# A pre-LN transformer layer with a sentence-routed FFN: another order of work in the last sample's FFN

### Which function is being tuned?

```python
def layer(x, ...):                       # x: (32, 2048, 1024) f32
    x = x + attention(layernorm(x), W_qkv, W_o)      # 16 heads, causal, RoPE
    return x + ffn(layernorm(x), ...)

def ffn(x, ln_g, ln_b, bn_g, bn_b, bn_mean, bn_var, Wr, br, W_down, b_down, W_up, b_up):
    z = (x - mean(x)) * rsqrt(var(x) + EPS) * ln_g + ln_b
    z_sent = mean(z, axis=1)                         # one vector per sample
    z_bn = (z_sent - bn_mean) * rsqrt(bn_var + EPS) * bn_g + bn_b
    probs = softmax(z_bn @ Wr + br)                  # 8 experts
    idx = argmax(probs); gate = probs[idx]
    h = relu(z @ W_down[idx] + b_down[idx])          # (2048, 64)
    y = h @ W_up[idx] + b_up[idx]                    # (2048, 1024)
    return y * gate
```

### What does the change do?

In the last sample alone, VectorE instead of GpSimd adds tiles 14 and 15 into acc. The mean's matmuls write bank 6 instead of bank 4 and go ahead of tile 15's transposes. In every sample the gather of the up rows counts on a semaphore of its own, and the bias matmuls and the scaling of the down rows wait only for the gather of the down rows. In the last sample again, H blocks 0 to 3 go to banks 0 to 3; blocks 0 and 1 run ahead of the Y tiles, block 2 after Y tile 3 and block 3 after Y tile 7. A Y tile takes a pair of banks, 4 and 5 or 6 and 7, and one 1024-wide addition.

```diff
--- before.py
+++ after.py
@@ -328,6 +328,7 @@
     s_xs = [sem(f"xs_ld{i}") for i in range(2)]
     s_ss = [sem(f"xs_st{i}") for i in range(2)]
     s_su = [sem(f"xu_st{i}") for i in range(8)]
+    s_gau = sem("gather_up_ld")
     s_fin, s_ga, s_gb = (sem(n) for n in ("last_st", "bn_scale", "bn_affine"))
     s_bn, s_st1, s_ln1, s_rs1, s_u1, s_tr, s_u1T, s_vmm, s_vev = (
         sem(n) for n in ("bn_a", "stats1", "ln1", "rstd1", "u1", "tr", "u1T", "vmm", "vev"))
@@ -372,6 +373,9 @@
             return s_ss[t - 12], 16 * (s + 1)
         return (s_su[t - 8], 16 * (2 * s + 2)) if t < 12 else (s_sr[t - 14], 16 * (9 * s + 1))
 
+
+    def sum_bank(q):
+        return 4 if q < BC - 1 else 6
 
     def y_loaded(q, t):
         return s_xr[t % 2], 16 * (9 * q + 2 + t // 2)
@@ -563,9 +567,10 @@
         def route_sum(q):
             e.wait_ge(s_c, 16 * NCONST)
             e.wait_ge(s_acc, (q + 1) * NT)
-            e.wait_ge(s_zT, (q + 1) * NT)
+            if q < BC - 1:
+                e.wait_ge(s_zT, (q + 1) * NT)
             for c in range(DC):
-                ins = e.matmul(bank(4)[:, c:c + 1], acc[:, c * 128:(c + 1) * 128],
+                ins = e.matmul(bank(sum_bank(q))[:, c:c + 1], acc[:, c * 128:(c + 1) * 128],
                                ones[:, 0:1], start=True, stop=True, skip_group_check=True)
             ins.then_inc(s_rt, 1)
 
@@ -583,12 +588,34 @@
                      start=True, stop=True).then_inc(s_rt, 1)
 
         def route_bias(q):
-            e.wait_ge(s_gat, 32 * (q + 1))
+            e.wait_ge(s_gat, 16 * (q + 1))
             for c in range(DC):
                 ins = e.matmul(bank(5)[0:HE, 0:1], wdg[:, c * HE:(c + 1) * HE],
                                cols[:, DC + c:DC + c + 1],
                                start=(c == 0), stop=(c == DC - 1))
             ins.then_inc(s_rt, 1)
+
+        def h_last(tb):
+            if tb == 0:
+                e.wait_ge(s_rtd, RT_DVE * BC)
+                e.wait_ge(s_x1, BC * NT)
+                e.wait_ge(s_zT, BC * NT)
+            for c in range(DC):
+                ins = e.matmul(bank(tb)[0:HE, :], wdsel[:, c * HE:(c + 1) * HE],
+                               aT[:, c * S + tb * 512:c * S + tb * 512 + 512],
+                               start=(c == 0), stop=(c == DC - 1))
+            ins.then_inc(s_h, 1)
+
+        def y_last(t):
+            q, b = BC - 1, 4 + 2 * (t % 2)
+            e.wait_ge(s_hev, q * NQB + t // 4 + 1)
+            e.wait_ge(s_sel, 2 * BC)
+            if t >= 2:
+                e.wait_ge(s_yev, 2 * q * NT + 2 * (t - 1))
+            for nb in range(2):
+                e.matmul(bank(b + nb), hT[0:97, t * 128:(t + 1) * 128],
+                         wupsel[0:97, nb * 512:(nb + 1) * 512],
+                         start=True, stop=True).then_inc(s_y, 1)
 
         def hmm(q, tb):
             g = q * NQB + tb
@@ -601,15 +628,6 @@
                                aT[:, c * S + tb * 512:c * S + tb * 512 + 512],
                                start=(c == 0), stop=(c == DC - 1))
             ins.then_inc(s_h, 1)
-
-        def ymm(q, x, b):
-            t, nb = x // 2, x % 2
-            if x == 0:
-                e.wait_ge(s_hev, (q + 1) * NQB)
-                e.wait_ge(s_sel, 2 * (q + 1))
-            e.matmul(bank(b), hT[0:97, t * 128:(t + 1) * 128],
-                     wupsel[0:97, nb * 512:(nb + 1) * 512],
-                     start=True, stop=True).then_inc(s_y, 1)
 
         e.wait_ge(s_id, 16)
         tr(0)
@@ -669,18 +687,20 @@
                 if s + 1 < BC and t == NT - 2:
                     tr((s + 1) * NT)
         q = BC - 1
-        for t in range(13, NT):
-            ztr(q * NT + t)
+        ztr(q * NT + 13)
+        ztr(q * NT + 14)
         route_sum(q)
+        ztr(q * NT + 15)
+        e.wait_ge(s_zT, (q + 1) * NT)
         route_logits(q)
         route_spread(q)
         route_bias(q)
-        for tb in range(NQB):
-            hmm(q, tb)
-        for x in range(2 * NT):
-            if x >= 4:
-                e.wait_ge(s_yev, 32 * q + x - 3)
-            ymm(q, x, 4 + x % 4)
+        h_last(0)
+        h_last(1)
+        for t in range(NT):
+            y_last(t)
+            if t in (3, 7):
+                h_last(t // 4 + 2)
 
     def scalar_program(e):
         e.preload_act_table_set("natural_log_exp_and_others")
@@ -730,7 +750,8 @@
             e.wait_ge(s_h, g + 1)
             if tb == 0:
                 e.wait_ge(s_rtd, RT_DVE * (q + 1))
-            e.activation(hT[0:HE, tb * 512:(tb + 1) * 512], bank(4 + tb % 2)[0:HE, :],
+            b = 4 + tb % 2 if q < BC - 1 else tb
+            e.activation(hT[0:HE, tb * 512:(tb + 1) * 512], bank(b)[0:HE, :],
                          AF.Relu, bias=bdsel[:, 0:1]).then_inc(s_hev, 1)
 
         def bn_scale():
@@ -878,7 +899,7 @@
             b = RT_DVE * q
             e.wait_ge(s_rt, RT_PE * q + 1)
             e.wait_ge(s_gb, 5)
-            e.scalar_tensor_tensor(zbn[:, :], bank(4)[:, 0:DC], 1.0 / S, gA[:, :],
+            e.scalar_tensor_tensor(zbn[:, :], bank(sum_bank(q))[:, 0:DC], 1.0 / S, gA[:, :],
                                    ALU.mult, ALU.mult).then_inc(s_rtd, 1)
             e.wait_ge(s_rtd, b + 1)
             e.tensor_add(zbn[:, :], zbn[:, :], gB[:, :]).then_inc(s_rtd, 1)
@@ -914,10 +935,11 @@
                                    ALU.mult, ALU.add).then_inc(s_rtd, 1)
 
         def select_down(q):
-            e.wait_ge(s_gat, 32 * (q + 1))
+            e.wait_ge(s_gat, 16 * (q + 1))
             e.tensor_mul(wdsel[:, :].rearrange("p (c h) -> p c h", h=HE),
                          wdg[:, :].rearrange("p (c h) -> p c h", h=HE),
                          cols[:, 0:DC].unsqueeze(2).to_broadcast([128, DC, HE]))
+            e.wait_ge(s_gau, 16 * (q + 1))
             e.tensor_scalar(wug[0:65, 0:D], wug[0:65, 0:D], gi[0:65, 0:1], None,
                             ALU.mult).then_inc(s_rtd, 1)
             e.wait_ge(s_rt, RT_PE * q + 4)
@@ -942,6 +964,17 @@
             else:
                 to = x_tile(q, t)
             e.tensor_add(to[:, h], bank(b), to[:, h]).then_inc(s_yev, 1)
+
+        def yadd_last(t):
+            to = x_tile(BC - 1, t)
+            e.wait_ge(s_y, 2 * (BC - 1) * NT + 2 * t + 2)
+            e.tensor_add(to[:, :], bank(4 + 2 * (t % 2), 2), to[:, :]).then_inc(s_yev, 2)
+
+        def accumulate_last(t):
+            n = (BC - 1) * NT + t
+            e.wait_ge(s_t, n + 1)
+            e.wait_ge(s_acc, n)
+            e.tensor_add(acc[:, :], acc[:, :], t32[n % 2][:, :]).then_inc(s_acc, 1)
 
         def bn_affine():
             e.wait_ge(s_c, 16 * NCONST)
@@ -1036,14 +1069,16 @@
                         stats1(n1 + 3)
             norm2(s, NT - 1)
         q = BC - 1
+        accumulate_last(14)
+        accumulate_last(15)
         route_mean(q)
         route_softmax(q)
         route_pick(q)
         route_rows(q)
         select_down(q)
         select_up(q)
-        for x in range(2 * NT):
-            yadd(q, x, 4 + x % 4)
+        for t in range(NT):
+            yadd_last(t)
 
     def gpsimd_program(e):
         def load_wqk(P):
@@ -1104,7 +1139,7 @@
                                  ).then_inc(s_gat, 16)
             e.indirect_dma_start(out=wug[:, :], out_offset=None, in_=wut_d[:, :],
                                  in_offset=bass.IndirectOffsetOnAxis(ap=rid[1][0:65, 0:1], axis=0)
-                                 ).then_inc(s_gat, 16)
+                                 ).then_inc(s_gau, 16)
 
         def clear_hidden(q):
             e.wait_ge(s_acc, (q + 1) * NT)
@@ -1164,7 +1199,7 @@
                 for i, at_it in REST_AT.items():
                     if at_it + 4 == it:
                         normalise(group(s, i))
-            for t in range(NT):
+            for t in range(NT if s + 1 < BC else NT - 2):
                 accumulate(s, t)
                 if s + 1 < BC and t == 1:
                     e.wait_ge(s_s, (s + 1) * NS)
```

### What did one profiled run look like?

One profiled execution on the slowest core, in us unless ns is written; L12 is line 12 of the kernel. 1 busy time (PEld: TensorE's weight loads), 2 busy tenths in 40 slices (PEclk: granted clock), 3 DMA queues, 4 the chain that ended last, 5 costly groups with the idle time before them and its releaser, 6 DMA issues.

```text
span 2120.8 us, 72634 instructions; the slowest of 8 cores (2111.1 to 2120.8 us)
## 1 busy us (share of the span) xinstructions
PE 1960.5 (92%) x26600; PEld 1089.4 (51%) x26600; DVE 1125.5 (53%) x2128; ACT 1354.7 (64%) x1755; POOL 1208.7 (57%) x1300
## 2 busy tenths in 40 slices
PE   6999999999999999979998999997999999999786
PEld 3455555544545555544545555554454555555342
DVE  5544444459544454437854444443975444445384
ACT  2377777756357777775526777776543777777460
POOL 0467777636076777744427777673534677777161
PEclk9999999999999999999999999999999999999895
DMA  9110000368402121157721221217850212211704
GB/s 231 51 23 13 13 13 13 87 144 235 124 22 62 53 74 59 43 149 226 224 71 33 67 66 52 72 42 200 246 178 26 61 52 62 62 52 58 223 1 169
DMA packets 52734, 193.58 MB, mean 91 GB/s; under 512 B 6446, under 2 KB 6574, under 8 KB 52146
## 3 DMA queue, kind: packets, MB, share of 16 engines
q1 hardware_dynamic: 42482, 153.27, 20.4%
q0 software_dynamic: 9920, 35.68, 10.4%
HBM read 163.75 MB, written 58.72 MB: 105 GB/s over the span
## 4 chain that ended last, share of the span: by engine, by line
PE 73%; DVE 11%; issue 6%; DMA 4%; ACT 3%; POOL 2%; DVEq 1%; ACTq 0%; POOLq 0%; SPq 0%
PE ps L457 26%; PE ps L507 19%; PE ps L443 12%; PE ps L408 10%; ACT PT L775 3%; DVE xu L854 2%; PE ps L420 2%; DVE st6b L860 2%; DMA xr<-x_d 2%; DVE st6b L861 2%; PE ps L386 1%; PE ps L600 1%; DMA wvb<-wv 1%; DMA xu<-x 1%; DVE rb L836 1%
## 5 line engine op out<-in xcount | busy, mean ns | idle before, releaser
L775 ACT ACTIVATE PT<-ps 128x1024 bf16<-128x1024 f32 (+3 forms) x1280 | 1094.0, 895 | 335.8 <-PE ps L443 313.0
L457 PE MATMUL ps<-PT,ones_b 64*64 64x512 bf16 (+3 forms) x5120 | 715.5, 353 | 32.7 <-DVE rb L836 25.4
L457 PE MATMUL ps<-PT,vsb 64*64 64x512 bf16 (+3 forms) x5120 | 715.0, 353 | 14.1 <-DVE rb L836 4.2
L507 PE MATMUL ps<-uT,wqkb 64*64 64x512 bf16 x7168 | 478.9, 378 | 6.5 <-DVE t1b L827 5.6
L1064 POOL TENSOR_TENSOR qks<-qks,ropeB_s 128x512 f32<-128x512 f32 x256 | 329.1, 1286 | 207.2 <-DVE t1b L827 207.2
L457 PEld LDWEIGHTS ps<-PT,ones_b 64*64 64x64 bf16 x5120 | 318.1, 104 | 157.5 <-issue 104.4
L457 PEld LDWEIGHTS ps<-PT,vsb 64*64 64x64 bf16 x5120 | 317.7, 104 | 137.3 <-issue 82.3
L1080 POOL TENSOR_SCALAR_AFFINE_SELECT PT<-PT 128x256 bf16<-128x256 bf16 x512 | 205.1, 409 | 218.9 <-ACT PT L775 216.7
L835 DVE COPY nrm<-ps 128x512 f32<-128x512 f32 x128 | 88.5, 692 | 441.0 <-PE ps L457 424.8
L507 PEld LDWEIGHTS ps<-uT,wqkb 64*64 64x64 bf16 x7168 | 231.1, 106 | 139.4 <-issue 46.7
L443 PE MATMUL ps<-qk1q,qk1k 64*64 64x512 bf16 (+3 forms) x2560 | 245.7, 356 | 27.8 <-ACT PT L775 23.3
(11 more groups left out here) (104 smaller groups left out, 1890.8 us busy)
## 6 DMA issues: line engine op xcount, KB each, us to landing
xa<-x SPq DMA_DIRECT2D x64, 512.0 KB, 5.5
xr<-x_d SPq DMA_DIRECT2D x48, 512.0 KB, 3.2
out<-xr SPq DMA_DIRECT2D x48, 512.0 KB, 2.8
xu<-x SPq DMA_DIRECT2D x44, 512.0 KB, 20.0
x_d<-xu SPq DMA_DIRECT2D x36, 512.0 KB, 10.7
wqkb<-wqk POOLq DMA_DIRECT2D x32, 512.0 KB, 5.7
wvb<-wv POOLq DMA_DIRECT2D x16, 512.0 KB, 14.5
wob<-wo POOLq DMA_DIRECT2D x16, 512.0 KB, 16.3
```

The lines of the kernel that those rows point to most:

```text
L457: ins = e.matmul(bank(4 + total)[64 * h:64 * h + 64, sg:512], ones_b[r, :] if total else vsb[r, v:v + 64], PT[I % NPT][r, 512 * h + sg:512 ...
L507: ins = e.matmul(bank(6 + w)[m:m + 64, :], wqk[P % 2][rr, col:col + 64], uT[rr, c * S + qb * 512:c * S + qb * 512 + 512], start=(x == 0), ...
L775: e.activation(dst, src, AF.Exp, bias=-CSHIFT, scale=0.125).then_inc(s_exp, 1)
```

### What were the times without the change?

| What | Value |
|---|---|
| median of 3 runs | 2122.6 us (2122.22 to 2123.25) |
| the profiled execution's own time | 2122.58 us |
| its span, slowest core (5) | 2120.8 us; the eight cores 2111.1 to 2120.8 us |
| busy share, PE / DVE / ACT / POOL | 92% / 53% / 64% / 57% |
| sample 3, a tile's transposes from 2066.39 (PE L386, x8) | 1.01 us |
| the copy of a tile's transposes into aT from 2067.50 (ACT L721) | 1.01 us |
| two-bank 1024-wide addition (DVE L854, PSUM + SBUF, f32) | 1.23 us |
| gather of the down rows, issued 2078.13 | landed after 3.5 us |
| gather of the up rows, issued 2079.43 | landed after 3.96 us, at 2083.39 |
| scaling of the up rows (DVE L921) | 0.74 us |
| starts of the four H activations (ACT L733) | 2089.52, 2091.41, 2093.13, 2094.86 |
| end of the last Y addition | 2115.72 |
| 512 KB stores of sample 3, issue to landing | 3.8 us (tiles 0 to 7), 4.5 us (tiles 8 to 15) |
| highest rate of the stores in a slice | 424 GB/s |

### What happened to the run time?

New time over old: 0.9975, so close to no change.

The changed kernel took 2117.57 us (median of 9 runs) against 2123.44 us for the kernel before on the same chip (9 runs): ratio 0.9975, 95% interval 0.9965 to 0.9984, or 5.3 us less. In two of the nine runs of each kernel some cores showed a lower granted clock and took longer, and the ratio leaves these runs out, while the medians, which lie 5.9 us apart, are over all nine. Faster by over 0.2% had been given a chance of 0.14; the ratio says 0.25%, with 0.16% still inside its interval.

A forecast was written before the change was run, and what follows sets the result against it. Core 5's last 58 us were taken as the path, with VectorE's additions setting the pace after the first. Terms -6.0 + 0.8 + 4.3 - 0.8 = -1.7 us gave 2120.9 us, range 2117.8 to 2123.0.

The forecast's parts named there:

- the holes: Last sample's Y additions: gaps where VectorE starves during an inserted H block, counted at 1.3 us and 3.0 us.
- the price of the inserted H blocks: H blocks 2 and 3 between Y tiles: only one tile lies ahead, so each starves VectorE, costing 4.3 us together.
- The additions between the holes: Last sample's Y stage: VectorE sets the pace, 16 additions taking about 20.0 us against 19.2, costing 0.8 us.
- The time behind the last addition: Tail of stores at the kernel's end: stores at up to 424 GB/s lose some backlog, 0.8 us off.
- The mean: Before the router: sum starts 2.1 us earlier, 1.5 us goes back waiting for tile 15's copy, 0.5 us remains.
- The two gather semaphores: Before H: the 1.84 us bias matmul hides under the later gather; H starts 1.2 us sooner, 1.7 with the mean.
- The start of Y: First Y tile: H blocks 2 and 3 leave its way, 3.45 us; first addition 6.0 us earlier in all.

### Why was the forecast right up to the first addition and wrong behind it?

**The main cause.** The end of this kernel follows the first Y addition, because that is what starts the stores, and the sixteen stores of 512 KB take longer than the additions. The change brought the first addition 6.5 us forward (34.12 to 27.66 us after the start of the last two layer-norm tiles), and the end came 5.7 us forward; the device time fell from 2123.44 to 2117.57 us, ratio 0.9975 (0.9965 to 0.9984). From the first addition to the end it was 25.8 us before, 26.5 us after, 25.5 us with H blocks 2 and 3 in quarters between the Y tiles (no holes) and 26.1 us with all H blocks ahead of Y, although from the first addition to the end of the last it took 22.1 us with the change and 18.8 to 19.4 us with the other three. The proof is the pair of kernels that leave out every second store of the last sample: there, additions that end 3.9 us later because of the holes bring the end 3.9 us later, while with all the stores 3.1 us of such delay cost 0.8 us.

**Where the time of the holes went.** The backlog of stores covered only a part. In the changed kernel the DMA engines stood idle for 2.5 us within the stream of stores (median; 0.4 to 2.9 us by core), against 0.2 us with the quarters, so of 3.3 us of holes some 0.8 us were covered. While busy, however, they moved 399 GB/s instead of 375 GB/s (medians), which on 8.39 MB is worth 1.4 us (an estimate from the two rates). About 1 us was left: the bulk of the stores, up to where a core's rate falls below 100 GB/s, ended 25.0 us behind the first addition, against 24.1 us with the quarters and 24.1 us before the change. On the three cores whose holes came to 1.9 us in all it was 24.1 us too, on the five with 3.3 to 3.6 us it was 25.0 to 25.6 us. Why the rate was higher no run here shows.

**The step that failed: the price of the inserted H blocks.** The prediction let VectorE set the pace and charged both holes in full, 4.3 us, with 0.8 us back from a shorter tail. It took the pace of the additions for that of the whole stage. Measured, two terms in it were mis-sized and one was mis-thought.
- The holes were 3.3 us at the median, not 4.3 us. H block 2 ran at the full granted clock and left 0.97 us where 1.3 us were counted. Block 3, counted at 3.0 us, left 2.3 us on core 3 of the changed kernel, and on three of the eight cores it too left about 1.0 us. The granted clock of 0.56 from which both were priced was an average over the whole last stretch before the change, in which the clock fell after the first additions, as core 5 of that kernel shows (the third number from the end: 0.76, then 0.50):

```profile
2097.80:2101.80 4.00, 3.01 (x7) 0.69 (x7) 4.00 (x7) 0.00 (x0) 0.00 (x0) 0.76 0.81 327
2101.80:2105.80 4.00, 3.90 (x8) 0.72 (x7) 4.00 (x8) 0.00 (x0) 0.00 (x0) 0.50 1.04 359
```

- The additions between the holes took 18.8 us in all, not 20.0 us: the 1024-wide ones were 0.4 us cheaper than the 19.2 us of the 512-wide ones, where a cost of 0.8 us was forecast. They are recorded at 1.22 us each, but start 1.13 to 1.20 us apart. (With all H blocks ahead of Y they took 19.4 us.)
- The time behind the last addition shrank by 2.2 us (6.58 to 4.39 us by the medians), not 0.8 us. This is the mis-thought term: it was taken for a latency that loses a little backlog, and it is mostly a queue of stores. Taking the holes out let it grow to 6.7 us; halving the stores let it fall to 3.1 us in both kernels. A hole lets the queue drain, and most of it is paid back behind the last addition. The prediction had read this tail from core 5 alone, 5.1 us, the shortest of the eight (5.1 to 7.1 us).

**The mean: right.** VectorE's two additions took 2.55 us for GpSimd's 5.38 us and the sum started 2.3 us sooner (2.1 forecast); 1.5 us of it went back, as forecast, because tile 15's transposes now follow the sum and the logits wait for their copy. Left at the logits: 0.9 us (0.5 forecast).

**The two gather semaphores: right.** The 1.84 us of bias matmuls moved under the second gather, and H started 2.1 us sooner in all (1.7 forecast), 1.2 us of it won between logits and H. With the mean and the gathers alone the end came 2.6 us sooner in the trace, and the timed ratio was 0.9989 (0.9976 to 1.0001).

**The start of Y: right.** 6.5 us sooner, against 6.0 us. With two of the four H blocks moved behind the first Y tiles, the first addition came 3.5 us ahead of where it was with all four in front (27.66 against 31.20 us), and the end 3.15 us. With the H and Y part alone the end came 2.5 us sooner, but its timed ratio of 1.0002 (0.9966 to 1.0039) doesn't resolve that. Its first addition came 4.4 us sooner, so 1.8 us of that did not reach the end: its holes cost as much as the change's (the bulk of the stores ended 25.0 us behind the first addition), and the rest lies in the remainder described next.

The errors all lay on one side: 0.5 us at the first addition, 2.2 us during the additions, 1.4 us behind them, together the 4.0 us between the 1.7 us forecast and the 5.7 us seen.

What stays open is the size of the last 0.8 us between the change and the quarters: the tail differs by over 2 us from core to core in one and the same kernel. A part of that scatter is a remainder behind the bulk of the stores. The rates of core 5 of the changed kernel show it (window 2085 to 2121 us, slices of 0.9 us; the core ends at 2106.5 us):

```profile
GB/s 382 414 423 437 405 269 0 0 364 423 432 423 391 360 391 414 391 410 410 196 23 27 23 0 0 0 0 0 0 0 0 0 0 0 0 0 0 0 0 0
q8 instruction: 1, 0.02, 0.3%
```

For 3.0 us it moves 23 to 27 GB/s, about what one of sixteen DMA engines carries (420 / 16 = 26, an estimate). The remainder was 1.8 us on cores 1 and 4 and at most 0.4 us on the other five. On just these three cores a packet of the instruction queue (q8) was moved in the last 8 us. With the H and Y part alone seven cores had such a packet there and remainders of 0.8 to 3.0 us, and the eighth 0.2 us. But before the change three cores had 0.8 us without one, so that the packet is the cause is not shown.

### What carries over to other kernels?

Where a stage ends in a stream of stores, look at the DMA share of that stretch and at each store's time to landing before charging a hole in the compute. If the share is near 1 and the time to landing grows, the start of the first store sets the end, and short holes are nearly free: here 1.9 us cost nothing that can be seen, 3.3 us about 1 us, and with half the stores the whole hole was paid. Splitting the work to avoid them then buys little. A clock read as an average over a stage is not the clock at the spot where the new work goes in. Read the tail on every core, not on the slowest alone, and count from a point that both kernels share.

### What did the runs show of the hardware?

A core's stores ran at two levels with the DMA engines busy all the time: on core 0 of the kernel before, 404 to 439 GB/s in the first half of the stage and 322 to 375 GB/s in the second. This limits sixteen 512 KB stores to 20 us at 420 GB/s and 24 us at 350 GB/s (8.39 MB). The Trainium skill, HBM Reference, Specifications (TRN2), says that two cores share a domain of the HBM, and that a core gets about 425 GB/s alone and about 358 GB/s with its neighbour streaming. Both levels agree with these figures; that the neighbour was streaming during the low level no run here shows, as the cores' times have no common zero.

Additions of 1024 f32 elements from PSUM, each recorded at 1.22 us, started 1.13 us apart while TensorE's granted clock was mostly full (eight in 9.14 us, so (9.14 - 1.22) / 7) and on average 1.20 us apart when it was mostly half (eight in 9.59 us). Those of 512 elements, recorded at 0.68 us, started 0.60 us apart (sixteen in 9.66 us), 1.20 us for a pair. The Trainium skill, VectorE: DVE Perf Modes, section on the TRN2 errata, says that a large tile pays the latency between instructions once where small ones pay it for each. The 0.07 us saved for each pair at full clock agrees with that in direction; at half clock nothing was saved.
